# Attention scores and row maxima: from three bf16 parts on 96 rows to two fp32r parts on two 64-row halves

## The edit

q and k are split into two fp32r parts instead of three bf16 parts; three part products stand on 48 rows, and the two parts of the maximum on two more. The stack is held twice, on partitions 0 to 49 and 64 to 113: heads 0 and 2 in the lower half, heads 1 and 3 in the upper. A score uses the half of its head. A pair of maximum halves is now one head on each half of the rows, for 512 of the keys: `max_at` places one half beside the score of an odd unit and the other beside the score of the next unit. VectorE reduces such a pair to two numbers, and one more operation takes the larger over the two halves of the keys. The third parts, and the operations on GpSimd, ScalarE and VectorE that made them, go; a stack is loaded by 12 transfers as before, 6 for q and 6 for k, and two transfers instead of one bring the maxima. The value product keeps its place, behind the third score of a step. The ring of token rows of the experts' stage has four places instead of five.

```diff
-Q_PARTS = (0, 0, 1, 1, 0, 2)
-K_PARTS = (0, 1, 0, 1, 2, 0)
+Q_PARTS = (0, 0, 1)
+K_PARTS = (0, 1, 0)
+HALF = 64
...
-    AHEAD = 5
-    SLOTS = (1, 2, 5, 8)
-    PASS = (1, 104)
-    TURN_AT = 111
-    NEXT_PASS = (111, 20)
+    AHEAD = 3
+    SPREAD = 1.8
+    TURN_AT = 57
...
-    XGR = 5
+    XGR = 4
...
+        def max_at(v):
+            if v < AHEAD:
+                return TURN_AT + 2 + 2 * v
+            return 1 + 2 * int((v - AHEAD) * SPREAD / 2 + 0.5)
...
-                dve.tensor_reduce(qmax[:, v:v + 1], psum[:, at:at + 2 * BANK], AX_X, ALU.max).then_inc(mx_read, 1)
+                keys, pair = v % 2, v // 2
+                dve.tensor_reduce(qmax[:, keys, :, pair], psum[:, at:at + 2 * BANK].rearrange("p (h k) -> p h k", h=2),
+                                  AX_X, ALU.max).then_inc(mx_read, 1)
...
+            def half_product(m, v, bank, half):
+                keys, pair = v % 2, v // 2
+                head, qt = pair // KT, pair % KT
+                rows = slice(HALF * half, HALF * half + KROWS)
+                return pe.matmul(banks[bank + half], QS[m % RING][rows, head, P * qt:P * (qt + 1)],
+                                 KS[m % RING][rows, BANK * keys:BANK * (keys + 1)], start=True, stop=True)
...
-            def max_pair(m, v):
+            def first_half(m, v):
                 pe.wait_ge(mx_read, PAIRS * m + v - 1)
                 if v == 1:
                     pe.wait_ge(mrows_done, m)
-                maximum_product(m, v, pair_bank(v))
+                half_product(m, v, pair_bank(v), 0)
+
+            def second_half(m, v):
+                half_product(m, v, pair_bank(v), 1).then_inc(mx_done, 1)
...
-            def beside(n, s, k):
-                begin, end = slot(s, k)
+            def beside(n, u):
                 if n + 1 < NGRP:
-                    for v, at in enumerate(places(PASS, PAIRS - AHEAD)):
-                        if begin < at <= end:
-                            max_pair(n + 1, AHEAD + v)
-                    if begin < TURN_AT <= end:
+                    for v in range(AHEAD, PAIRS):
+                        if u == max_at(v) + 1:
+                            second_half(n + 1, v)
+                    for v in range(AHEAD, PAIRS):
+                        if u == max_at(v):
+                            first_half(n + 1, v)
+                    if u == TURN_AT:
                         turn_maxima(n + 1)
...
-                        pe.matmul(banks[bank_of(u, p, last_group)], KS[p][0:KROWS + 3, P * kt:P * (kt + 1)],
-                                  QS[p][0:KROWS + 3, r, BANK * qb:BANK * (qb + 1)], start=True, stop=True).then_inc(st_done, 1)
-                        beside(n, s, r)
+                        rows = slice(HALF * (r % 2), HALF * (r % 2) + KROWS + MROWS)
+                        pe.matmul(banks[bank_of(u, p, last_group)], KS[p][rows, P * kt:P * (kt + 1)],
+                                  QS[p][rows, r // 2, BANK * qb:BANK * (qb + 1)], start=True, stop=True).then_inc(st_done, 1)
+                        beside(n, u)
```

## The computation

```python
q = (x @ Wq).reshape(B, T, 16, 16)              # 16 heads of 16
k = (x @ Wk).reshape(B, T, 4, 16)               # 4 key groups, each shared by 4 heads
v = (x @ Wv).reshape(B, T, 4, 16)
scores = jnp.einsum('bqhd,bkhd->bhqk', q, k) * SCALE
weights = jax.nn.softmax(scores, axis=-1)
out = jnp.einsum('bhqk,bkhd->bqhd', weights, v)
x + out @ Wo + moe(xn)                          # 16 experts, 4 of them for each token
```

## Where the time went without the edit

| what | us |
|---|---|
| median of three runs (1107.66 to 1112.74) | 1111.95 |
| profiled execution: own time / span | 1114.03 / 1112.0 |
| busy: TensorE / VectorE / ScalarE | 1053.8 / 846.4 / 741.9 |
| score product, bf16, 99 rows x 512 columns (L1194), mean x1024 | 0.385 |
| maximum half, bf16, 96 rows x 512 columns (L1080), mean x1024 | 0.395 |
| projection product, fp32r, 128 rows x 512 columns (L263), median x48 | 0.392 |
| maximum of 128x1024 (L850), mean x512 | 1.218 |
| copy of the output out of PSUM (L983), mean x32 | 0.682 |

### Profiler output for the unedited kernel

How to read it: one execution, slowest core, us unless ns; L and a number is a source line. 1 busy time by engine, 2 the same in 40 slices (tenths; PEclk the granted TensorE clock), 3 DMA queues, 4 the chain that set the end, 5 groups by cost and what they waited for, 6 DMA issues and landing times.

```text
span 1112.0 us, 18582 instructions
## 1 busy us (share of the span) xinstructions
PE 1053.8 (95%) x6436; PEld 488.2 (44%) x6436; DVE 846.4 (76%) x1170; ACT 741.9 (67%) x1442; POOL 524.3 (47%) x514
## 2 busy tenths in 40 slices
PE   5998899999999999999999999999999999999996
PEld 4871122222222222222299999995222222222236
DVE  7879998888888888888755555556887888888315
ACT  5860466667777777777766566566777777777870
POOL 1440404903877776768300000003868888877800
PEclk9995799999999999999999999999999999999998
DMA  5637104051432534525056667667594964856306
GB/s 166 178 108 113 58 1 106 2 105 23 84 75 105 151 121 126 155 87 170 9 166 203 205 206 228 195 208 150 76 167 81 168 92 63 123 102 117 50 13 227
DMA packets 137113, 132.92 MB, mean 120 GB/s; under 512 B 32000, under 2 KB 120576, under 8 KB 137024
## 3 DMA queue, kind: packets, MB, share of 16 engines
q1 hardware_dynamic: 110384, 95.36, 33.0%
q0 software_dynamic: 25408, 35.97, 16.7%
q10 hardware_dynamic: 1232, 0.42, 0.1%
HBM read 73.59 MB, written 56.66 MB: 117 GB/s over the span
## 4 chain that ended last, share of the span: by engine, by line
PE 72%; DVE 14%; DMA 5%; ACT 4%; issue 3%; SPq 1%; DVEq 0%; ACTq 0%
PE psum L1160 18%; PE psum L1080 17%; PE psum L1194 17%; PE psum L263 16%; DVE qmax L850 8%; DMA ring<-xg 3%; ACT probs L739 3%; PE psum L1236 2%; PE psum L1256 1%; DMA attn_inv<-inv 1%; DVE stats L806 1%; DVE rest L860 1%; DVE xT_lo L837 1%; DMA XB<-x_in 0%; DMA attn_sum<-O_sb 0%
## 5 line engine op out<-in xcount | busy, mean ns | idle before, releaser
L739 ACT ACTIVATE probs<-psum 128x512 f32<-128x512 f32 x1024 | 551.2, 599 | 191.8 <-PE psum L1194 168.9
L850 DVE TENSOR_REDUCE qmax<-psum 128x1 f32<-128x1024 f32 x512 | 603.7, 1218 | 95.2 <-PE psum L1080 94.2
L1080 PE MATMUL psum<-KS,QS 96*128 96x512 bf16 x1024 | 319.4, 395 | 15.1 <-DVE qmax L850 13.3
L640 POOL DMA_INDIRECT XB<-yg,slots x128 | 198.0, 1547 | 275.2 <-DMA yg<-y_sb 227.5
L1194 PE MATMUL psum<-QS,KS 99*128 99x512 bf16 x1024 | 318.1, 385 | 2.0 <-ACT probs L739 1.2
L1160 PE MATMUL psum<-probs,V 128*32 128x512 f32 x2048 | 274.2, 607 | 4.1 <-ACT probs L739 1.9
L1194 PEld LDWEIGHTS psum<-QS,KS 99*128 99x128 bf16 x1024 | 94.5, 97 | 335.7 <-ACT probs L739 261.7
L1080 PEld LDWEIGHTS psum<-KS,QS 96*128 96x128 bf16 x1024 | 95.4, 99 | 117.8 <-DVE qmax L850 50.7
L626 POOL DMA_INDIRECT xg<-XB,slots x128 | 123.0, 961 | 42.1 <-issue 40.8
L998 DVE TENSOR_TENSOR fx_lo<-psum,fx_hi 128x512 fp32r<-128x512 f32 x72 | 49.7, 691 | 52.9 <-ACT fx_hi L748 52.8
L1160 PEld LDWEIGHTS psum<-probs,V 128*32 128x32 f32 x2048 | 40.6, 108 | 110.8 <-ACT probs L739 104.9
(11 more groups left out here) (204 smaller groups left out, 1075.1 us busy)
## 6 DMA issues: line engine op xcount, KB each, us to landing
ring<-xg SPq DMA_DIRECT2D x72, 260.0 KB, 3.0
yg<-y_sb SPq DMA_DIRECT2D x72, 256.0 KB, 2.1
QS<-q_parts SPq DMA_DIRECT2D x96, 128.0 KB
XB<-x_in SPq DMA_DIRECT2D x16, 512.0 KB, 5.7
attn_num<-O_sb SPq DMA_DIRECT2D x64, 64.0 KB
num_sb<-attn_num SPq DMA_DIRECT2D x8, 512.0 KB, 5.9
out<-XB SPq DMA_DIRECT2D x8, 512.0 KB, 8.1
q_parts<-part SPq DMA_DIRECT2D x8, 384.0 KB, 2.6
```

The source lines that it names most:

```text
L640: pool.indirect_dma_start(XB[:, t, 0:D], None, yg[:, :], bass.IndirectOffsetOnAxis(slots[:, k, t:t + 1], 0), compute_op=ALU.add).then_inc( ...
L739: act.activation(probs[s % 2][:, r, :], banks[bank_of(u, p, n == NGRP - 1)][:, :], ACT.Exp, scale=SCALE).then_inc(exp_done, 1)
L850: dve.tensor_reduce(qmax[:, v:v + 1], psum[:, at:at + 2 * BANK], AX_X, ALU.max).then_inc(mx_read, 1)
L1080: last = pe.matmul(banks[bank + half], QS[p][0:KROWS, head, P * qt:P * (qt + 1)], KS[p][0:KROWS, BANK * half:BANK * (half + 1)], start=Tru ...
```

## On the chip

The kernel now needs 21.3% more time.

The kernel became slower: 1350.34 us (median of four runs, 1340.26 to 1364.64) beside 1110.81 us for the kernel before on the same chip, a ratio of 1.213 (95% interval 1.205 to 1.221). The profiled execution of the changed kernel has a span of 1338.5 us, 226.5 us more than the 1112.0 us of before. A run over 1.5% above the fastest of its kernel counts as slow, and every ratio and every time from here on is taken from the other, fast runs alone (for the changed kernel 1349.45 us).

The account below looks back on a forecast made before the run. The prediction took VectorE to become the limit of the steady attention groups. Thirteen groups x 3.5 us is 46 us, with perhaps 3 us before the first group: 1112 - 49 = 1063 us, range 1035 to 1100.

Parts of the forecast that it names:

- the halves run together, at about the old rate: Scores and maximum halves: both array halves work at once, fp32r at bf16's rate (392 beside 385 ns); otherwise 1112 us.
- VectorE becomes the limit, and 45.5 falls to about 42 us: Steady attention groups: VectorE's maxima 37.9 us, two output copies and about 2 us of chain and turning, 41 to 42 us.
- TensorE's step would be 1.86 us: Attention key step: four scores of 0.217 us and a value product of 0.99 us, 1.86 us instead of 2.73.
- the expert stage [gains] little or nothing: Expert stage: little or no gain, along with the projection, groups 0, 1 and the last, and the end.
- Groups 0 and 1, put at no gain as well: First two attention groups: gain little or nothing from the change.
- strongest rival: Attention steps: TensorE waiting for VectorE gets half its clock, about 3.7 us a step, end near 1130 us; slower 0.10.
- the last group kept 1.00: Last attention group: it waits for ScalarE yet keeps clock 1.00, put forward against the half-clock rival.
- 3 us less before the first group: Before the first attention group: lighter splitting of q and k gives perhaps 3 us.

## Afterwards

### Why the prediction was wrong

The forecast was 1063 us, by putting each score and half of a maximum side by side on the two 64-row halves. The kernel took 1350.3 us instead of 1110.8.

**The main cause is that TensorE now stands, in its own in-order queue, waiting for VectorE's maxima; the second is the ring of token rows of the experts, one place shorter.** With the ring at five places again the changed kernel took 1237.9 us, about 112 us less. With the maxima also cut to a quarter of their width, and not one product of TensorE changed, it took 1083.7 us, another 154 us less. About 20 us of those 154 come up to the end of group 0, where VectorE sets the pace with full maxima in any case. Both together account for the whole loss of 239.5 us, and for the 27 us by which that kernel is under the one before. The short maxima take VectorE's work away along with the waits, so 154 us is the price of the coupling to VectorE as a whole; how the maxima were dealt out is a part of it, and with five places an even dealing alone took 48.7 us off.

**Right: the halves run together, at about the old rate.** A score on one half of the rows and half a maximum on the other start in the same 0.01 us and take 0.49 to 0.50 us each. These records are longer than the old ones (0.385 and 0.395 us), but four scores of the last group, two on each half, took 0.73 us from first to last at full clock instead of 1.04. With VectorE out of the way groups 1 to 8 took 44.0 us instead of 46 to 52.

**Wrong: "VectorE becomes the limit, and 45.5 falls to about 42 us."** The sum took VectorE's 41 to 42 us of work as the time of a group. That holds only if VectorE never waits, and here it waited 180.7 us for products over the run (94.2 before), because TensorE waited for it in turn. PSUM has two places for pairs; a half product for a third pair stands at the head of TensorE's queue until VectorE has read the first, and every score behind it stands too. Three times a group two pairs fall on one unit (one score and its exponential, four to a step), and each time two steps together took 1.7 us longer; the two copies of the output, which go between VectorE's maxima, cost 1.1 us each. At full clock that is 16 x 2.61 = 41.8, plus 3 x 1.7, plus 2 x 1.1: about 49 us; group 12, with all but two steps at full clock, took 50.6. Spreading the pairs evenly, with five places for rows, took the kernel from 1237.9 to 1189.2 us and moved part of the wait to the turning of the maxima. Before the change TensorE was 99% busy in these groups and VectorE 86%, with a maximum due every 46.2/32 = 1.44 us. Now a pair falls due every two units, 1.31 us at 2.61 us a step, and a maximum takes 1.18 us: VectorE can win back only 0.13 us a pair (worked out, not run) of what a double pair or a copy has cost. The Trainium skill says, in "TensorEngine Tiling (Array Packing)", section "PSUM Bottleneck", that tiling speeds up TensorE but not the emptying of PSUM, which may become the bottleneck; the trace agrees, with a maximum of 1220 ns after and 1218 ns before.

**Wrong: that TensorE's step would be 1.86 us.** With VectorE out of the way a step took 2.61 us. The chain runs from a score (0.44) to its exponential (0.60), the next score that has a bank (0.49) and the value product (1.00). The forecast of about 42 us a group was near what that loop allows (41.8), but for another reason than the one given.

**Wrong: "the expert stage [gains] little or nothing."** The diff takes the ring of token rows from five places to four, and the sum had no term for it. The stage went from 213.9 to 306.7 us, and the one line put into the kernel before, alone, cost 82.6 us. There one pair of row tiles followed the other after 3.97 us on average instead of 2.84, and 71 such distances make 80 us: the load of the rows is asked for one pair later, takes 3.0 us to land, and TensorE's transposes waited 54.7 us for it instead of 3.3. Groups 0 and 1, put at no gain as well, took 127.4 us instead of 107.5, at clocks of 0.70 and 0.76 instead of 0.95 and 0.93.

**The clock: the danger was named, its part was misjudged.** The forecast gave a half clock as its strongest rival, at 1130 us, and held against it that the last group kept 1.00. The clock did fall: 0.87 to 0.93 over groups 2 to 7, 0.50 all through the last group. In groups 3 to 7 that is some 2.5 to 5 us of the 51.8 to 54.4, by the difference to the 49 us at full clock, and in the last group 18.9 us (54.3 instead of 35.4). At full clock the groups would still be longer than the 46.2 us of before. And the fall is a consequence in groups 1 to 8: with the maxima shortened, and the same products, they ran at 1.00. No long standstill was needed for it: in groups 2 to 7 of the changed kernel the clock fell six times though no gap between TensorE's records was over 1.13 us, and with short maxima, where it didn't fall, none in groups 1 to 8 was over 0.5 us. The Trainium skill's "TensorE: Matmul & The Clock Gate", section "HAM oscillation — how this bites in real kernels", describes how a matmul kernel that waits for transfers between its bursts of matmuls is throttled again and again in mid-kernel; these runs agree for waits on another engine, as the clock stayed at 1.00 in groups 1 to 8 once those waits were gone.

**Wrong: 3 us less before the first group.** The first exponential came at 121.1 us instead of 119.6, although the third part of each split was gone.

### What to carry to other kernels

When the busiest engine is made faster, don't take the next engine's busy time as the new time: look at how many buffers stand between them and at what is dealt out in lumps, for one late item in an in-order queue holds up everything behind it, as the half products did here. Read the small constants of a diff too: a ring one place shorter cost 82.6 us in a stage that the change didn't otherwise touch. And spread the work of the engine that will be tight evenly, with its odd jobs (here the copies and the turning of the maxima) given slots of their own.

### What the runs showed of the hardware that was not expected

The same last group, with the same instructions, has two speeds. In the changed kernel it took 54.3 us at a clock of 0.50 from end to end, and with evenly spread pairs too; with five places for token rows alone it took 35.4 us at 1.00. The granted clock was 0.50 just ahead of it in the first case (1235 to 1245 us) and 1.00 in the other (1165 to 1175 us), and in each it stayed as it was. The timeline of the changed kernel there shows a step of 3.34 us:

```profile
1271.37 1.94 PE L1161 MATMUL psum<-probs,V 128*32 128x512 f32 x8 [0.26 <-ACT probs L729]
1273.23 0.50 PEld L1202 LDWEIGHTS psum<-QS,KS 50*128 50x128 f32 x4 [1.66 <-ACT probs L729]
1273.24 1.22 PE L1202 MATMUL psum<-QS,KS 50*128 50x512 f32 x4
...
1274.71 1.94 PE L1161 MATMUL psum<-probs,V 128*32 128x512 f32 x8 [0.26 <-ACT probs L729]
```

And that of the changed kernel with five places for rows a step of 2.18 us:

```profile
1190.71 0.73 PE L1205 MATMUL psum<-QS,KS 50*128 50x512 f32 x4
1191.89 0.16 PEld L1164 LDWEIGHTS psum<-probs,V 128*32 128x32 f32 x8 [0.88 <-ACT probs L732]
1191.89 1.06 PE L1164 MATMUL psum<-probs,V 128*32 128x512 f32 x8 [0.45 <-ACT probs L732]
1192.89 0.30 PEld L1205 LDWEIGHTS psum<-QS,KS 50*128 50x128 f32 x4 [0.84 <-ACT probs L732]
1192.89 0.74 PE L1205 MATMUL psum<-QS,KS 50*128 50x512 f32 x4
```

At half the clock a value product takes 1.94 us instead of 1.06 and four scores 1.22 instead of 0.73. With each score issued twice, at 1.00, the group took 39.4 us: more work at the high clock was faster than less at the low one. Which of the two levels a run has there was the level just ahead of the group; why the clock was high or low at that moment is not settled by these runs.
